# A routed attention kernel laid out anew: slots of two tiles, three stages, the mask as a scalar behind the expert products

### What does this kernel compute?

```python
# conditioning, for each tile
attn_in = tanh(einsum('bsd,da->bsa', hidden, W1) + b1)
scores = einsum('bsa,a->bs', attn_in, v)
# mask by the tile's kind: prefix (l <= j), postfix (l >= j) or all but l == j
p = softmax(where(mask, scores[:, None, :], NEG_INF))
pooled = einsum('bjl,bld->bjd', p, hidden) / cnt[..., None]
# routing
logits = xn @ sn - sigmoid(gates)          # xn, sn: normalised pooled rows, columns of sim
mask = relu(logits) > 0, and the best two where that leaves none
routing_weights = softmax(where(mask > 0, gated, NEG))
# projections of the chosen experts, causal attention, output
q = einsum('tc,ecd,te->td', x, q_proj, m)  # k and v alike
attn = softmax(causal(q k^T / sqrt(D)))
final = einsum('td,edc,te->tc', attn @ v, o_proj, m * routing_weights)
return x_in + final
```

### What was edited?

The program is written anew around a pair of tiles. A slot handles a new pair (F), the projections of the pair before it (Q), and attention with output of the pair before that (A_). TensorE multiplies the unmasked halves of the pooled rows with an expert's weights in one of two banks, by turns. VectorE (ScalarE for expert 0) takes the bank, multiplies each row by `mask_share` as a scalar, and adds it to `qkv`. TensorE may write a bank again once it has been taken. Softmax is no longer normalised before the transposes: the inverse sums go into the row scalars. Small vector operations of the router cover two tiles at a time. The bias of the pooling mask is computed by ScalarE instead of GpSimd. The weights of the output are broadcast by `own_row` matmuls in four parts of a pair. The input is read a second time, into `xo_sb`, where the output is added.

The diff cut to its core:

```diff
-    LAGS = (0, 1, 1, 2, 3, 4)
+    LAG_Q, LAG_A = 1, 2
...
-                    dve.tensor_tensor(
-                        out=pooled_e[:, M.slot(2), e, :, :].rearrange("p h (c s) -> p (h c) s", s=S),
-                        in0=pool_hl[:, M.slot(PR), :, :].rearrange("p h (c s) -> p (h c) s", s=S),
-                        in1=mask_wide[:, e:e + 1, :].broadcast_to([P, 2 * NC, S]),
-                        op=ALU.mult).then_inc(pooled_e_ready, 1)
+            def take_first(Q, t):
+                act.wait_ge(expert_ready, Q.n * 2 * E + t * E + 1)
+                act.activation(qkv[:, Q.slot, t, :], ps_qkv[0][:, 0:D3], ACT.Copy,
+                               scale=mask_share[:, Q.slot, t, 0:1]).then_inc(first_taken, 1)
+            def take_expert(Q, t, e):
+                i = t * E + e
+                dve.wait_ge(expert_ready, Q.n * 2 * E + i + 1)
+                if e == 1:
+                    dve.wait_ge(first_taken, Q.n * 2 + t + 1)
+                else:
+                    dve.wait_ge(rest_taken, Q.n * 2 * (E - 1) + t * (E - 1) + e - 1)
+                dve.scalar_tensor_tensor(out=qkv[:, Q.slot, t, :], in0=ps_qkv[i % 2][:, 0:D3],
+                                         scalar=mask_share[:, Q.slot, t, e:e + 1], in1=qkv[:, Q.slot, t, :],
+                                         op0=ALU.mult, op1=ALU.add).then_inc(rest_taken, 1)
...
+            def weighted_low(A_, t):
+                dve.wait_ge(ao_hi_ready, A_.n * 2 + t + 1)
+                dve.tensor_tensor(out=ao_lo[:, t, :, :], in0=ao_e[:, t, :, :], in1=ao_hi[:, t, :, :],
+                                  op=ALU.subtract).then_inc(ao_split, 1)
...
+                # VectorE, the slot's sequence
+                run(x_low, F)
...
+                run(take_expert, Q, 0, 1)
+                run(max_attention, A_)
+                run(take_expert, Q, 0, 2)
+                run(take_expert, Q, 0, 3)
+                run(max_front, F)
+                run(take_expert, Q, 0, 4)
+                run(attention_weights, A_)
+                run(take_expert, Q, 0, 5)
+                run(take_expert, Q, 0, 6)
+                run(weigh, A_, 0, 0)
+                run(take_expert, Q, 0, 7)
+                run(weigh, A_, 0, 1)
+                run(pooled_low, F, 0)
+                run(pooled_low, F, 1)
+                run(weigh, A_, 1, 0)
+                run(take_expert, Q, 1, 1)
+                run(weighted_low, A_, 0)
+                run(weigh, A_, 1, 1)
+                route(Router.take_products, Router.join_parts, Router.shares)
+                run(take_expert, Q, 1, 2)
+                route(Router.norms)
+                run(weighted_low, A_, 1)
+                route(Router.guard_norms, Router.inverse_norms, Router.logit_scales)
+                run(take_expert, Q, 1, 3)
+                route(Router.scale_logits, Router.logits, Router.differences, Router.comparisons)
+                run(take_expert, Q, 1, 4)
+                run(add_x, A_, 0)
+                route(Router.gates, Router.two_best, Router.set_mask)
+                run(take_expert, Q, 1, 5)
+                route(Router.keep_mask, Router.sum_weights, Router.inverse_weights)
+                run(take_expert, Q, 1, 6)
+                run(find_bits, F)
+                run(take_expert, Q, 1, 7)
+                run(add_x, A_, 1)
...
-                sum_products(ps_qkv[Q.slot(2)][:, 0:D3], products, e, bits)
+            def qkv_expert(Q, i, bits):
+                t, e = divmod(i, E)
...
+                taken(Q, i - 2)
+                psum = ps_qkv[i % 2]
+                hi, lo = (pool_hl[:, Q.slot, t, k, :].rearrange("p (c s) -> p c s", c=NC) for k in range(2))
+                with pe.If((bits & (1 << i)) != 0):
+                    for c in range(NC):
+                        pe.matmul(psum[:, 0:D3], hi[:, c, :], w_hi[:, e, c, :], start=(c == 0), stop=False)
+                        pe.matmul(psum[:, 0:D3], hi[:, c, :], w_lo[:, e, c, :], start=False, stop=False)
+                        pe.matmul(psum[:, 0:D3], lo[:, c, :], w_hi[:, e, c, :], start=False, stop=(c == NC - 1))
+                pe.matmul(psum[:, 0:2], zeros16[:, 0:P], zeros16[:, 0:2], start=False, stop=True,
+                          skip_group_check=True).then_inc(expert_ready, 1)
...
+            def out_expert(A_, j, bits):
+                t, e = divmod(j, E)
+                if e == 0:
+                    pe.wait_ge(ao_split, A_.n * 2 + t + 1)
+                    after(pe, y_ready, A_.n * 2 + t)
...
+                # TensorE, the slot's sequence
+                run(transpose_x, F)
+                run(transpose_qk, A_)
...
+                q(0, 1)
+                run(hidden, F)
+                run(attention_scores, A_)
+                q(2, 3)
+                run(scores, F)
+                q(4)
+                run(transpose_p2, A_)
+                q(5)
+                run(transpose_p1, F)
+                run(attention_output, A_)
+                run(transpose_weights, A_)
+                q(6)
+                run(pooling, F)
+                run(widen_weights, A_, 0, 0)
+                q(7)
+                run(widen_weights, A_, 0, 1)
+                q(8)
+                run(widen_weights, A_, 1, 0)
+                q(9)
+                o(0, 1)
+                run(widen_weights, A_, 1, 1)
+                run(router_products, F)
+                o(2, 3)
+                q(10)
+                o(4, 5)
+                q(11)
+                o(6, 7)
+                q(12)
+                o(8, 9)
+                q(13)
+                o(10, 11)
+                q(14)
+                run(count_tokens, F)
+                o(12, 13, 14, 15)
+                q(15)
```

More of the change, by code:

```diff
@@ L275, in after, with slots @@
                 eng.wait_ge(semaphore, value)
[L277 to L282, removed]
         def stages(lap, c, peeled):
-            tiles = [Tile(lap, c - lag) for lag in LAGS]
-            return [None if peeled and not 0 <= t.n < B else t for t in tiles]
-        def slots(eng, one_slot, laps=LAPS):
+            pairs = [Pair(lap, c - lag) for lag in (0, LAG_Q, LAG_A)]
+            return [None if peeled and not 0 <= p.n < PAIRS else p for p in pairs]
+        def slots(one_slot, eng, laps=LAPS):
             for c in range(LOOP_FROM):
@@ L337, in _, with slot @@
-            slots(sp, slot, LAPS - 1)
-            for par in range(2):
-                sp.wait_ge(y_stored[par], 16 * (B // 2))
+                if e == EARLY_WEIGHTS:
+                    sp.dma_start(x_sb[:, 1, :, :], x[2:4, :, :].rearrange("t s c -> s t c")).then_inc(x_in[1], 16)
+            for e in range(E):
+                sp.dma_start(wo_raw[:, e, :], wo[e, :, :]).then_inc(wo_in, 16)
+            def slot(F, Q, A_):
+                ahead = F.back(-1) if F is not None else None
+                if ahead is not None and not (isinstance(ahead.n, int) and (ahead.n < RING or ahead.n >= PAIRS)):
+                    sp.wait_ge(pool_ready, (F.n - 1) * 2 + 2)
+                    sp.dma_start(x_sb[:, ahead.slot, :, :], rows(x, ahead)).then_inc(x_in[ahead.slot], 16)
+                if Q is not None:
+                    after(sp, y_stored[Q.slot], 32 * Q.turn)
+                    sp.dma_start(xo_sb[:, Q.slot, :, :], rows(x, Q)).then_inc(xo_in[Q.slot], 16)
+                if A_ is not None:
+                    for t in range(2):
+                        sp.wait_ge(y_ready, A_.n * 2 + t + 1)
+                        sp.dma_start(out[bass.ds(A_.n * 2 + t, 1), :, :].rearrange("o s c -> (o s) c"),
+                                     xo_sb[:, A_.slot, t, :]).then_inc(y_stored[A_.slot], 16)
@@ L341, in _ @@
+            slots(slot, sp, LAPS - 1)
+            for i in range(RING):
+                sp.wait_ge(y_stored[i], 32 * (PAIRS // RING))
         @block.gpsimd
@@ L369, in _ @@
             link(pool.memset(halves[:], 0.5))
-            for e in range(E):
+            for e in range(2 * E):
                 last = pool.memset(bit_e[:, e:e + 1], float(2 ** e))
@@ L435, in slot, with kinds_of_pair @@
[L435 to L441 removed]
+            def kinds_of_pair(F):
+                after(pool, block_ready, (F.n - 1) * 2)
+                after(pool, chosen_ready, F.n - 1)
+                pool.tensor_copy(kind[:, F.slot, :, :], kinds[:, bass.ds(F.n * 2, 2), :]).then_inc(kind_ready, 1)
@@ new lines, in sum_of_squares @@
+            def sum_of_squares(F):
+                for t in range(2):
+                    pool.wait_ge(pool_sq_ready, F.n * 2 + t + 1)
+                    after(pool, sq_summed, (F.n - 1) * 2 + t + 1)
+                    pool.tensor_tensor(out=sq_half[:, t, :, :], in0=pool_sq[:, t, 0:2, :], in1=pool_sq[:, t, 2:4, :],
+                                       op=ALU.add).then_inc(sq_halved, 1)
+                    pool.wait_ge(sq_halved, F.n * 2 + t + 1)
+                    after(pool, lg_ready, F.n)
+                    pool.tensor_tensor(out=sq_sum[:, t, :], in0=sq_half[:, t, 0, :], in1=sq_half[:, t, 1, :],
```

(171 more changed lines are left out.)

921 lines of the change are left out of this document (417 added, 504 removed).

### What did one profiled run look like?

How to read it: one execution, slowest core, us unless ns; L and a number is a source line. 1 busy time by engine, 2 the same in 40 slices (tenths; PEclk the granted TensorE clock), 3 DMA queues, 4 the chain that set the end, 5 groups by cost and what they waited for, 6 DMA issues and landing times.

```text
span 1390.5 us, 27669 instructions
## 1 busy us (share of the span) xinstructions
PE 1251.5 (90%) x8652; PEld 787.4 (57%) x8652; DVE 1062.0 (76%) x2925; ACT 460.8 (33%) x1171; POOL 437.4 (31%) x673
## 2 busy tenths in 40 slices
PE   2789997987999897889988989999999999889997
PEld 2456664654666555556655655665566565555663
DVE  4888778887868678788878877875777668788763
ACT  3433333333333233333323333332233323333322
POOL 4433223223323323332332332332323233233221
PEclk9999999998999999999999999999999999999999
DMA  7300001000100000110010000000000000100000
GB/s 207 90 1 32 31 17 32 32 20 31 31 32 17 33 31 17 33 32 24 24 33 31 17 33 23 25 32 18 31 20 28 33 17 31 33 17 32 24 9 31
DMA packets 34062, 44.69 MB, mean 32 GB/s; under 512 B 3680, under 2 KB 16480, under 8 KB 33888
## 3 DMA queue, kind: packets, MB, share of 16 engines
q1 hardware_dynamic: 33888, 42.27, 9.4%
HBM read 25.48 MB, written 16.78 MB: 30 GB/s over the span
## 4 chain that ended last, share of the span: by engine, by line
issue 48%; PE 26%; POOL 18%; DVE 5%; ACT 1%; POOLq 1%; DMA 0%; SPq 0%; ACTq 0%; DVEq 0%
PE ps_qkv L948 15%; POOL weight_blocks L421 7%; PE ps_out L948 4%; POOL sq_half L428 3%; DVE top L765 2%; POOL sq_sum L432 1%; POOL norm L391 1%; POOL bias L411 1%; PE ps_tall L881 1%; POOL bias L408 1%; POOL bias_tmp L409 1%; POOL bias_tmp L412 1%; PE ps_front L860 1%; PE ps_wide L927 1%; PE ps_tall L855 1%
## 5 line engine op out<-in xcount | busy, mean ns | idle before, releaser
L948 PE MATMUL ps_qkv<-w_hi,pooled_e 128*128 128x384 f16 x2563 | 675.5, 332 | 7.6 <-DVE pooled_e L614 4.5
L948 PE MATMUL ps_qkv<-w_lo,pooled_e 128*128 128x384 f16 x1288 | 428.0, 332 | 0.0
L948 PEld LDWEIGHTS ps_qkv<-w_hi,pooled_e 128*128 128x128 f16 x2563 | 254.4, 99 | 180.1 <-issue 24.1
L614 DVE TENSOR_TENSOR pooled_e<-pool_hl,mask_wide 128x1024 f16<-128x1024 f16 x512 | 332.1, 690 | 24.8 <-ACT mask_wide L490 22.3
L428 POOL TENSOR_TENSOR sq_half<-pool_sq 128x256 f32<-128x256 f32 x64 | 49.7, 776 | 540.6 <-ACT pool_sq L506 540.6
L948 PEld LDWEIGHTS ps_qkv<-w_lo,pooled_e 128*128 128x128 f16 x1288 | 127.8, 99 | 76.3 <-issue 6.0
L391 POOL TENSOR_TENSOR norm<-lg,half 128x1 f32<-128x1 f32 x64 | 61.4, 959 | 307.7 <-DVE lg L716 307.7
L421 POOL TENSOR_TENSOR weight_blocks<-own_block,weightT 16x1024 f16<-16x1024 f16 x64 | 139.0, 2172 | 48.9 <-ACT weightT L472 48.9
L948 PE MATMUL ps_out<-wo_lo,ao_hi 128*128 128x512 f16 x322 | 125.3, 389 | 0.0
L948 PE MATMUL ps_out<-wo_hi,ao_lo 128*128 128x512 f16 x322 | 125.1, 389 | 0.0
L948 PE MATMUL ps_out<-wo_hi,ao_hi 128*128 128x512 f16 x309 | 120.7, 391 | 3.6 <-issue 2.2
(11 more groups left out here) (160 smaller groups left out, 2075.8 us busy)
## 6 DMA issues: line engine op xcount, KB each, us to landing
x_sb<-in_x_dram SPq DMA_DIRECT2D x64, 256.0 KB, 2.7
out_dram<-y_sb SPq DMA_DIRECT2D x64, 256.0 KB, 2.0
w_raw<-in_L_ffn_q_proj_dram SPq DMA_DIRECT2D x8, 256.0 KB, 3.6
w_raw<-in_L_ffn_k_proj_dram SPq DMA_DIRECT2D x8, 256.0 KB, 4.0
w_raw<-in_L_ffn_v_proj_dram SPq DMA_DIRECT2D x8, 256.0 KB, 4.3
wo_raw<-in_L_ffn_o_proj_dram SPq DMA_DIRECT2D x8, 256.0 KB, 4.8
W_raw<-in_L_cond_W_dram SPq DMA_DIRECT2D x1, 256.0 KB, 3.0
itok_sb<-in_itok_B_dram SPq DMA_DIRECT2D x1, 32.0 KB, 4.3
```

The source lines that it names most:

```text
L614: dve.tensor_tensor(out=pooled_e[:, M.slot(2), e, :, :].rearrange("p h (c s) -> p (h c) s", s=S), in0=pool_hl[:, M.slot(PR), :, :].rearran ...
L948: pe.matmul(psum, a, b, start=False, stop=False)
```

### How long did it take before?

| what | value |
|---|---|
| median of 3 runs | 1392.38 us (1390.77 to 1395.34) |
| the profiled execution's span | 1390.5 us |
| TensorE (PE) busy | 1251.5 us, 90% of the span |
| VectorE (DVE) busy | 1062.0 us, 76% |
| ScalarE (ACT) busy | 460.8 us, 33% |
| GpSimd (POOL) busy | 437.4 us, 31% |
| mean granted clock of TensorE | 0.964 |

### Faster or slower?

The kernel now needs 13.0% more time.

The changed kernel takes 1574.89 us (median of 4 runs, 1572.88 to 1576.92), beside 1393.86 us for the kernel before: a ratio of 1.130, 95% interval 1.128 to 1.132. It is slower by 13%, and the forecast range ended at 1465 us.

A forecast was written before the change was run, and what follows sets the result against it. TensorE was taken to bound the kernel. The sum 1392 + 64 x (1.8 + 0.4 - 1.3 - 0.4) + 10 was given as about 1425; as waits might fall in old gaps, 1415 us was predicted, range 1330 to 1465.

The forecast's parts named there:

- TensorE bounds the kernel, VectorE does not: Whole kernel: TensorE busy 701.57 us of a 760 us stretch, so a change acts through its work and waits.
- Two forced waits in every slot: TensorE at output experts 0 and 8, waiting behind VectorE's additions of products 9 and 12: 2.0 and 1.5 us, 1.8 a tile.
- Other small waits and half clock together: Where experts are skipped, nothing covers additions and chains: 0.4 us a tile more in small waits, partly at half clock.
- those for the mask and the normalised p: TensorE's waits for the mask (25.8 us) and the normalised p (7.3 us) go, and some of the rest.
- The work falls: TensorE: mask broadcasts go, an estimated 0.4 us a tile; closing matmuls of every expert bring 0.2 back.
- Filling and draining 10 us: At the ends of the run: filling and draining with pairs costs about 10 us once.
- the 1.3 us a tile: TensorE's saving from waits that go (mask, normalised p, some others), with the work: about 1.3 us a tile.
- The rival that was named for the other side: Stalls too short to lower the clock, half-clock stretches vanish, queues run smoothly: about 1345 us; faster by over 0.3% had 0.34.

The follow-up runs named there:

- the first alone: Changed kernel with only VectorE's low half of the weighted attention moved ahead of the addition of product 9: 1506.01 us, one execution.

### Why was the prediction wrong?

It forecast 1415 us, slower by 22 us; measured were 1574.89 us, slower by 181 us. The direction was right, the size was wrong by a factor of eight.

The main cause of the measured time is the order of steps in the two queues. Twice in every slot of two tiles, TensorE's next step needs a result of VectorE that stands, in VectorE's fixed order, behind the addition of the product TensorE has just finished. TensorE idles 66.2 and 55.1 us there over the run, and behind many of these waits its clock falls to half: the mean clock went from 0.964 to 0.923, and the loss to half clock from 50 to 121 us. Moving these two steps of VectorE one place forward brought the kernel from 1575 to 1460 us; putting other matmuls between producer and user as well brought it to 1394.64 us, 0.1% from the kernel before. So with four steps in another order, 180 of the 181 us are gone. What the layout costs elsewhere and what it saves cancel out in that kernel: 35 us more idle time than before, about 26 us less work and 7 us less half clock.

Point by point:

- *TensorE bounds the kernel, VectorE does not.* Right. VectorE lost 306 us of busy time and the kernel got slower.
- *Two forced waits in every slot, 2.0 and 1.5 us.* Right in place, and nearly in size: 66.2 us in 32 waits is 2.1 us each, and 55.1 us in 31 is 1.8 us each. The parts were off both ways: the addition took 617 ns, not the 530 that were estimated from 512 columns, and the signals, put at 0.3 us, are short. From the end of the last matmul of product 9 to the start of output expert 0 it takes 1.84 us at 713 us, with 0.04 us before the addition and 0.05 us before the matmul.
- *Other small waits and half clock together, 0.4 us a tile, 26 us.* This is the step that failed, by the most: in place of 26 us the trace has about 163, namely 71 us more half clock and 92 us of new waits outside the two places (with what filling and draining adds). The forecast charged each wait with its own length and left the clock about where it was in the kernel before. With the two waits filled by matmuls that nobody needs, the kernel took 1518.06 us instead of 1574.89, although 76 us of work had been added for 75 us of waits: idling in 75 us of them had cost another 57 us through the clock. The Trainium skill, "TensorE: Matmul & The Clock Gate", section "HAM oscillation — how this bites in real kernels", tells of a kernel in which a wait for DMA ahead of every tile lets the clock fall back every time, so that the loss is paid once for each tile. This trace agrees in that regular waits bring the clock down: it falls to 0.50 behind a wait of 1.85 us that ends at 715 us. It differs in that the fall doesn't come every time: 23 stretches at the lower level begin behind the 63 waits.
- *The same item, as to the small waits.* The idle time outside the two waits was to fall, as those for the mask and the normalised p went (66.7 us in the whole run of before). They did go, but it rose from 139.0 to 164.3 us (285.6 - 121.3), so there are 92 us of others. New are 32.0 us for the four parts of the widened weights, which alternate between TensorE and VectorE on one bank, 20 us for products that VectorE hadn't added yet, 15.1 us for the weights at the start, and 56 us of issue (idle time in which TensorE waited for nothing that the profile shows), where before had 18. Of the 56 us, 27.5 lie at one place, once in each of 31 slots: between the transposes of q and k and the slot's first product, where TensorE reads two words of bits. There the gap comes both where the first product is skipped (23 times, 0.93 us) and where it isn't (8 times, 0.76 us). The other 28.0 us lie mostly around the branches that skip experts, 0.3 us each. The Trainium skill, "Runtime: NRT & Kernel Launch", section "Instruction fetch mechanics", states that a taken branch has to wait for a fetch where its target lies outside the instructions at hand. No run here changed the branches or the reading of the bits, so it isn't shown that this is what the gaps are.
- *The work falls.* 0.4 us a tile less for the mask and 0.2 more for the closing matmuls, 13 us in all; measured 34 us less (23, if half clock is counted only where TensorE is busy). The term was in the right direction, and too small.
- *Filling and draining 10 us.* By the starts of the slots, the first transpose of each, it is about 20: a pair takes 46.8 us in the steady part (from 97.69 to 1454.27 us, 29 slots), 32 of them 1497, and 77 are left; before, a tile takes 20.8 us (from 87.89 to 1317.22 us, 59 tiles), 64 of them 1333.5, and 57 are left.
- *The sum.* The fall of TensorE's work was taken off twice, once within the 1.3 us a tile and once as 0.4, and the terms as written give 1434, not 1425. Without the double it would have been about 1460, still 115 us short: half clock and the other waits are what was missing. That the forecast named the right direction rests on the two forced waits, which it had nearly right.

The rival that was named for the other side, stalls too short to lower the clock and about 1345 us, fell in both parts: the clock went down to 0.923, and the queues didn't run smoothly. The best order that was tried reached a clock of 0.969 and no more than the time of before.

### What carries over to other kernels?

When two in-order queues hand work back and forth, write the two sequences side by side and look, at each wait of the bounding engine, for what stands in the other queue between the result it needs and the step it has just completed; move the producer one place forward, or put an independent step of the bounding engine between. A wait of TensorE of some 2 us that comes in every slot cost 1.6 to 1.9 times its length here (180 us for 113 us of waits with all four steps moved, 69 for 36 with the first alone, one execution), as the stretch behind it often runs at half clock; so add the clock to the sum wherever a change makes regular gaps. To tell the clock from the wait, fill the gap with few large matmuls that nobody needs; with many small ones the same test came out 8 us slower here, as new idle time came in elsewhere.

### What did the runs show of the hardware?

In the changed kernel the clock fell without any long gap: in one slot TensorE's idle gaps in the 8 us up to the fall were 1.16, 1.85, 0.42 and 0.39 us, and one of 0.89 us had just begun; it was busy for 4.2 us in all. It stayed at the lower level for about 7 us although the engine had no gap in the last 6 of them.

TensorE was faster with more work: 352 matmuls of 512 columns that nobody needs made the kernel 57 us faster. With 1536 matmuls of 128 columns for about the same filled time it was 8 us slower, with 32 us of idle time at the start of slots that no wait in the profile explains and that the 352 didn't bring.

The layout in pairs can keep pace but has less at the ends. With the four steps reordered, a pair takes 40.9 us in the steady part (from 96.23 to 1281.68 us, 29 slots), beside 41.7 us for two tiles before; the 26 us are lost again in filling and draining (1391.6 - 32 x 40.9 = 83, beside 57).
